# Norm weights loaded one expert earlier, down-weight decoding moved to the finishing stage, and one PSUM read moved to ScalarE in a decoder block

**Profile.** How to read it: one execution, slowest core, us unless ns; L and a number is a source line. 1 busy time by engine, 2 the same in 40 slices (tenths; PEclk the granted TensorE clock), 3 DMA queues, 4 the chain that set the end, 5 groups by cost and what they waited for, 6 DMA issues and landing times.

```text
span 1257.2 us, 13428 instructions
## 1 busy us (share of the span) xinstructions
PE 951.1 (76%) x4522; PEld 495.2 (39%) x4572; DVE 821.0 (65%) x1507; ACT 574.1 (46%) x946; POOL 301.3 (24%) x288
## 2 busy tenths in 40 slices
PE   6922533531332489998998999999899899989997
PEld 6921211210121244443453444444345344444443
DVE  5698746585569867767768776785876766753111
ACT  0047655542444474355545546545544542642220
POOL 2006622210130213312321331331232133121220
PEclk9999776775665699999999999999999999999999
DMA  9964442323211101120020002002001000100000
GB/s 335 386 138 148 159 134 63 101 92 137 85 52 49 33 18 33 45 78 13 1 84 17 1 26 76 1 13 80 9 1 51 17 1 26 43 0 26 9 1 34
DMA packets 50388, 82.28 MB, mean 65 GB/s; under 512 B 13909, under 2 KB 15061, under 8 KB 50320
## 3 DMA queue, kind: packets, MB, share of 16 engines
q1 hardware_dynamic: 42512, 68.78, 16.4%
q0 software_dynamic: 7808, 12.64, 3.6%
HBM read 77.15 MB, written 14.71 MB: 73 GB/s over the span
## 4 chain that ended last, share of the span: by engine, by line
PE 27%; DVE 21%; ACT 15%; issue 11%; POOL 1%; DMA 1%; SPq 0%; DVEq 0%; ACTq 0%; POOLq 0%
PE psum L1566 5%; PE psum L1564 5%; PE psum L1565 5%; DVE hidden L1185 4%; PE psum L1548 3%; PE psum L1549 3%; PE psum L1551 3%; ACT L1393 2%; PE psum L1584 2%; DVE sum_v L1144 2%; ACT silu L1393 2%; DVE kt L1152 2%; ACT inverse L1378 2%; DVE shared_u L1202 1%; ACT L1378 1%
## 5 line engine op out<-in xcount | busy, mean ns | idle before, releaser
L1548 PE MATMUL psum<-xh,w_gu_h 128*128 128x512 f16 x704 | 273.1, 388 | 38.9 <-DVE hidden L1185 35.6
L1549 PE MATMUL psum<-xlo,w_gu_h 128*128 128x512 f16 x704 | 273.0, 388 | 0.0
L1084 POOL TENSOR_TENSOR hidden_l<-hidden,hidden_h 128x512 f16<-128x512 f32 x88 | 108.9, 1237 | 399.2 <-ACT hidden_h L1397 399.2
L1551 PE MATMUL psum<-xh,w_gu_l 128*128 128x512 f16 x704 | 184.2, 385 | 0.0
L1185 DVE SCALAR_TENSOR_TENSOR hidden<-psum,kd,silu 128x512 f32<-128x512 f32 x88 | 65.5, 745 | 153.6 <-ACT silu L1393 153.6
L1397 ACT ACTIVATE hidden_h<-hidden 128x512 f16<-128x512 f32 x88 | 55.4, 630 | 199.4 <-DVE hidden L1185 199.4
L1566 PE MATMUL psum<-w_d,hidden_l 128*128 128x512 f16 x352 | 133.4, 379 | 1.5
L1564 PE MATMUL psum<-w_d,hidden_h 128*128 128x512 f16 x352 | 133.4, 379 | 0.0
L1565 PE MATMUL psum<-w_d,hidden_h 128*128 128x512 bf16 x323 | 122.4, 379 | 0.0
L1548 PEld LDWEIGHTS psum<-xh,w_gu_h 128*128 128x128 f16 x704 | 69.7, 99 | 130.4 <-DVE hidden L1185 46.8
L1551 PEld LDWEIGHTS psum<-xh,w_gu_l 128*128 128x128 bf16 x704 | 70.2, 100 | 87.7 <-issue 8.0
(11 more groups left out here) (293 smaller groups left out, 1674.0 us busy)
## 6 DMA issues: line engine op xcount, KB each, us to landing
arena<-in_x SPq DMA_DIRECT2D x8, 1024.0 KB, 14.7
arena<-in_xT SPq DMA_DIRECT2D x8, 1024.0 KB, 14.6
x_ring<-in_x SPq DMA_DIRECT2D x8, 1024.0 KB, 5.9
vT<-in_ctx SPq DMA_DIRECT2D x32, 256.0 KB, 2.7
out<-hidden SPq DMA_DIRECT2D x32, 256.0 KB, 2.0
slot_rows<-arena SPq DMA_DIRECT2D x8, 768.0 KB, 4.4
w_d<-in_Wd SPq DMA_DIRECT2D x6, 512.0 KB, 13.5
w_d<-in_Wg SPq DMA_DIRECT2D x2, 1024.0 KB, 10.3
```

Of the source, the lines that this page charges most:

```text
L1084: pool.tensor_tensor(hl[:, j, :], h[:, j % 2, :], hh[:, j, :], ALU.subtract).then_inc(hl_ready, 1)
L1548: pe.matmul(bank(2 * b + n), p.w_gu_h[:, k, a], xh[:, k, :], start=(k == 0), stop=False)
L1549: pe.matmul(bank(2 * b + n), p.w_gu_h[:, k, a], xlo[:, k, :], start=False, stop=False)
L1551: mm = pe.matmul(bank(2 * b + n), p.w_gu_l[:, k, a], xh[:, k, :], start=False, stop=(k == KH - 1))
```

**Timings so far.**

| stretch, us | busy PE | busy DVE | busy ACT | granted PE clock | DMA share |
|---|---|---|---|---|---|
| 180 to 302 (experts 3 to 7) | 44.24 | 82.21 | 55.58 | 0.67 | 0.27 |
| 302 to 435 (finishing stage, first iterations) | 39.54 | 90.34 | 63.66 | 0.60 | 0.25 |
| 435 to 1257.2 (feed-forward products) | 773.19 | 519.79 | 379.07 | 0.98 | 0.08 |

**Computes.**

```python
def _bitlinear(x, w, nw):
    xn = _rmsnorm(x, nw, BIT_EPS)
    xq = _ste(_act_quant(xn), xn)          # round to -128..127 by the row's largest
    wq = _ste(_weight_quant(w), w)         # round to -1, 0, 1 by the mean of |w|
    return xq @ wq

def _mlp(x, wg, wd, ng, nd):
    y = _bitlinear(x, wg, ng)
    g, u = jnp.split(y, 2, axis=-1)
    return _bitlinear(jax.nn.silu(g) * u, wd, nd)
...
x = x + _L0_attn_ref(_layernorm(x), Wg, Wd, Ng, Nd, sWg, sWd, sNg, sNd, gate_norm_w, W_gate, W_shared_gate)
x = x + _L0_xattn_ref(16, 256, 512, time_decay, time_first, _layernorm(x), ctx_2048)
x = x + _L0_ffn_ref(_layernorm(x), gate_up_packed, gate_up_scales, down_packed, down_scales)

def _L0_ffn_ref(x, gate_up_packed, gate_up_scales, down_packed, down_scales):
    w_gu = _dequant_fp4(gate_up_packed, gate_up_scales, GROUP_SIZE)     # 2816 x 512
    w_down = _dequant_fp4(down_packed, down_scales, GROUP_SIZE)         # 512 x 1408
    gate, up = jnp.split(jnp.einsum('bsh,oh->bso', x, w_gu), 2, axis=-1)
    y = jnp.einsum('bsi,hi->bsh', jax.nn.silu(gate) * up, w_down)
    return y / jnp.sqrt(jnp.mean(y * y, axis=-1, keepdims=True) + EPS)
```

**Modification.** SyncE asks for the gain of an expert's first product one iteration earlier, as soon as the buffer is free, ahead of the store; the gain of the second product likewise. The finishing stage's gains, decay and bonus vectors are loaded during the mixture stage. The load, the split and the decoding of the down weights move from the mixture's last iterations to the finishing stage's first ones, in buffers that the hidden tiles use later. The subtraction that takes the experts' rounded hidden tile out of PSUM goes from VectorE to ScalarE, and VectorE's rounding of a late weight set waits for it. The quota of decoding chunks in iterations 4 to 6 falls from 3, 3, 2 to 2, 2, 2.

```diff
     def __init__(self, z, p, words, low, high, mag, sgn):
+        self.z, self.p, self.lift = z, p, p.scale_lift
+        self.words, self.low, self.high, self.mag, self.sgn = words, low, high, mag, sgn
...
@@ mixture, SyncE
-                sp.wait_ge(gained, ST)
-                for m in range(sets.FRONT, sets.N - 1):
-                    sets.sp_load(sp, m)
-                for e in range(E):
-                    if live(e + 2):
-                        gain_of_up(e + 2)
-                        gain_of_down(e + 2)
-                    store(e)
-                    if e == 1:
+                sp.dma_start(p.gain_up[:, :], t["sNg"].unsqueeze(0).to_broadcast([P, H])).then_inc(p.gains_in, 16)
+                sp.dma_start(p.gain_down[:, :], t["sNd"].unsqueeze(0).to_broadcast([P, F])).then_inc(p.gains_in, 16)
+                with nc.allow_non_contiguous_dma(reason="columns of 4 bytes"):
+                    sp.dma_start(p.decay[:, :], t["decay"].rearrange("(k p) -> p k", p=P)).then_inc(p.vec_in, 16)
+                    sp.dma_start(p.bonus[:, :], t["bonus"].rearrange("(k p) -> p k", p=P)).then_inc(p.vec_in, 16)
+                for r in range(-2, E):
+                    if r + 4 < E:
+                        gain_of_up(r + 4)
+                    if 2 <= r + 3 < E:
+                        gain_of_down(r + 3)
+                    if r == -2:
+                        for m in range(sets.FRONT, sets.N - 1):
+                            sets.sp_load(sp, m)
+                    if live(r):
+                        store(r)
+                    if r == 1:
                         sets.sp_load(sp, sets.N - 1)
-                    if e == 5:
-                        sp.wait_ge(decoded, dec.GATE_UP_STEPS)
-                        sp.dma_start(dec.low[:, 0:5 * H], t["d_scale_rows"]).then_inc(w_in, 16)
-                        sp.dma_start(dec.words[:, 0:5 * H // 2], t["d_words"]).then_inc(w_in, 16)
...
@@ mixture, VectorE
-                chunks += [d_split] + [lambda n=n: dec.down(dve, kdec, n) for n in range(4)]
-                chunks += [lambda part=part: dec.down_tail(dve, kdec, part) for part in range(2)]
-                quota = {-2: 1, -1: 1, 0: 1, 1: 0, 2: 0, 3: 0, 4: 3, 5: 3}
+                quota = {-2: 1, -1: 1, 0: 1, 1: 0, 2: 0, 3: 0, 4: 2, 5: 2, 6: 2}
...
                     if late(r + 5):
+                        dve.wait_ge(q2T_ready, 2 * r + 2)
                         sets.dve_round(dve, r + 5, set_total(r + 5))
-                    if live(r):
-                        quantised_hidden(r)
...
@@ mixture, ScalarE
+                def quantised_hidden(e):
+                    act.wait_ge(q2T_psum, e + 1)
+                    wait(act, down_done, e * ST)
+                    if late(e + 5):
+                        act.wait_ge(sets.total, e + 6)
+                    flat = q2T[:, :, :, :].rearrange("p j k c -> p (j k c)")
+                    act.activation(flat[:, 0:512], bank(6), ACT.Copy, bias=-ROUND).then_inc(q2T_ready, 1)
+                    act.activation(flat[:, 512:768], bank(7)[:, 0:256], ACT.Copy, bias=-ROUND).then_inc(q2T_ready, 1)
...
                     if live(r + 1):
                         gate(r + 1)
+                    if live(r):
+                        quantised_hidden(r)
                     if late(r + 4):
                         sets.act_sign(act, r + 4)
...
@@ finishing stage, SyncE
                 load_x(0)
-                sp.dma_start(gain_up[:, :], t["sNg"].unsqueeze(0).to_broadcast([P, H])).then_inc(gains_in, 16)
-                sp.dma_start(gain_down[:, :], t["sNd"].unsqueeze(0).to_broadcast([P, F])).then_inc(gains_in, 16)
-                with nc.allow_non_contiguous_dma(reason="columns of 4 bytes"):
-                    sp.dma_start(decay[:, :], t["decay"].rearrange("(k p) -> p k", p=P)).then_inc(vec_in, 16)
-                    sp.dma_start(bonus[:, :], t["bonus"].rearrange("(k p) -> p k", p=P)).then_inc(vec_in, 16)
+                sp.dma_start(dec.low, t["d_scale_rows"]).then_inc(p.w_in, 16)
+                sp.dma_start(dec.words, t["d_words"]).then_inc(p.w_in, 16)
                 for g in range(1, SLOTS_X):
                     load_x(g)
...
@@ finishing stage, VectorE
                         factors_down(s)
+                    if i == -2:
+                        dec.down(dve, kdec, 1)
+                    if i == -1:
+                        dec.down(dve, kdec, 3)
                     for step in range(KI):
...
                         mean(f, 0)
+                    if i == -3:
+                        dec.down(dve, kdec, 0)
+                    if i == -2:
+                        dec.down(dve, kdec, 2)
                     if live(n):
                         shared_qT(n, 0)
...
                             low(w, 2 * m - 1)
+                        if i == -1 and m == 2:
+                            dec.down_tail(dve, kdec, 0)
+                            dec.down_tail(dve, kdec, 1)
                         if live(f):
                             mean(f, m)
...
                 dve.wait_ge(vec_ready, 6)
+                dve.wait_ge(p.w_in, 64)
+                dec.split(dve, kdec, 1, 5 * H)
                 for i in range(-3, R + 1):
                     iteration(i)
...
@@ finishing stage, ScalarE
                     b = j % 2
+                    if g == 0 and j == 0:
+                        act.wait_ge(p.decoded, dec.GATE_UP_STEPS + dec.DOWN_STEPS)
                     act.wait_ge(gu_done, g * KI + j + 1)
```

More of the change, by code:

```diff
@@ L153, with __init__ @@
     GATE_UP_STEPS = 3 + 4 * 5
[L155 to L163, removed]
+    DOWN_STEPS = 3 + 4 * 5 + 8 + 3
+    def __init__(self, z, p, words, low, high, mag, sgn):
+        self.z, self.p, self.lift = z, p, p.scale_lift
+        self.words, self.low, self.high, self.mag, self.sgn = words, low, high, mag, sgn
     def split(self, dve, k, which, cols):
@@ L242, in build_mixture @@
         onehot = tail.bitcast(BF16).rearrange("p (a n q) -> p a n q", a=2, n=NT)
+        xg = sb("xg", [P, RING, ST, H], F32)
         cols = [a[:, 0:NT * S].bitcast(BF16).rearrange("p (n c s) -> p n c s", n=NT, c=2)
-                for a in (dec.mag, dec.sgn)]
-        xg = sb("xg", [P, RING, ST, H], F32)
+                for a in (dec.mag, xg[:, RING - 1, :, :].rearrange("p j h -> p (j h)").bitcast(I32))]
         nr = sb("nr", [P, RING, ST, 2], F32)
@@ L295, in build_mixture @@
         x_in, xT_in = [sem(f"mix_x_in{s}") for s in range(XS)], [sem(f"xT_in{s}") for s in range(XS)]
-        w_in, small_in, gate_ready = sem("w_in"), sem("small_in"), sem("gate_ready")
+        w_in, small_in, gate_ready = p.w_in, sem("small_in"), sem("gate_ready")
         made, maxed, step, const = sem("made"), sem("maxed"), sem("step"), sem("const")
@@ L304, in build_mixture @@
         shifted, expd = sem("shifted"), sem("expd")
-        decoded = sem("decoded")
         gain_up_in = [sem("gain_up_in0"), sem("gain_up_in1")]
@@ L466, in _ @@
                 k = Chain(dve, step)
-                kdec = Chain(dve, decoded)
+                kdec = Chain(dve, p.decoded)
                 def statistics(g):
@@ L670, in factors_up @@
                                       ALU.mult, ALU.mult).then_inc(den_ready, 1)
[L672 to L677, removed]
                 def gain_hidden(e):
@@ L983, in build_finish @@
         q2T = sb("shared_q2T", [P, G, KF, P], BF16)
-        gain_up = sb("gain_up", [P, H], F32)
-        gain_down = sb("gain_down", [P, F], F32)
+        gain_up, gain_down, decay, bonus = p.gain_up, p.gain_down, p.decay, p.bonus
         sf = sb("shared_factors", [P, 12, G], F32)
-        decay = sb("decay", [P, KH], F32)
-        bonus = sb("bonus", [P, KH], F32)
+        flat = lambda a, first, count: a[:, :, :].rearrange("p k n -> p (k n)").bitcast(I32)[:, first:first + count]
+        words, scales = 5 * H // 2, 5 * H // 2
+        dec = Decoder(z, p, flat(hh, 0, words), flat(hh, words, scales).bitcast(F16), flat(hl, 0, scales).bitcast(F16),
+                      flat(hl, scales, 3 * H // 2), flat(hl, scales + 3 * H // 2, 3 * H // 2))
         lift = sb("lift", [P, 2, KH], F32)
@@ L992, in build_finish @@
         na, nx = Norm(z, sb, sem, "norm_k", 1.0), Norm(z, sb, sem, "norm_x", X_SCALE)
-        vec_in, vec_ready, cleared, gains_in = (
-            sem("vec_in"), sem("vec_ready"), sem("rows_cleared"), sem("gains_in"))
+        vec_in, gains_in = p.vec_in, p.gains_in
+        vec_ready, cleared = sem("vec_ready"), sem("rows_cleared")
         combined, combining = sem("combined"), sem("combining")
@@ L1345, in iteration @@
                             combine(s, m + 1)
+                kdec = Chain(dve, p.decoded, dec.GATE_UP_STEPS)
                 k = Chain(dve, vec_ready, 2)
@@ L1668, in __init__ @@
         self.rstd, self.shift, self.r_bit = (self.norms[:, :, n] for n in range(3))
+        self.scale_lift = sb("scale_lift", [P, 2], F32)
+        self.gain_up = sb("gain_up", [P, z.H], F32)
+        self.gain_down = sb("gain_down", [P, z.F], F32)
```

(10 more changed lines are left out.)

**Effect.** Change in run time: -3.6%.

The kernel after takes 1213.29 us, median of 4 runs (1212.25 to 1214.76), against 1258.25 us before: a ratio of 0.9643, with a 95% interval of 0.9625 to 0.9662. That is 45 us less, inside the range, and 8.5 us more than the forecast sum of 36.5 us.

The account below looks back on a forecast made before the run. The prediction took VectorE to bound the experts' loop, busy or waiting at the gain multiply. Its terms summed as 29 + 8.5 + 3 + 1 - 5 = 36.5 us saved, giving 1222 us, range 1204 to 1240.

Parts of the forecast that it names:

- VectorE's wait for the gain is what a gain asked for ahead removes, and not all of it comes back: Experts' loop: asking a whole expert ahead removes VectorE's 44.0 us of waits over five experts, but not all is gained.
- 29 us from the loop: Experts' loop: the gain from asking for norm gains a whole expert ahead, counted as 29 us of 44.0 us waits.
- gives nothing by itself; it joins that same loop: Experts' loop: moving the rounded tile's PSUM read from VectorE to ScalarE was claimed to gain nothing by itself.
- 15 us an expert, and 18 where a weight set is rounded: Experts' loop: spacing once it closes over ScalarE and TensorE, against measured spacings of 20 to 28 us.
- 8.5 us for VectorE's decoding behind the last rows: Loop's end: without VectorE's down-weight decoding until 300.55 us, the stage ends 8.5 us earlier, store included.
- 3 us for factors that waited behind it: Loop's end: 3 us gained from factors that no longer wait behind decoding.
- 1 us gained at its start: Finishing stage: the 6.27 us bonus load leaves the chain, but the weights' split waits for 1.25 MB: 1 us gained.
- 5 lost to the tail of the down weights: Finishing stage: the 6 us tail stands ahead of the next group's norm, whose keys TensorE needs: 5 us lost.
- The way to a slower kernel that was named: Loop keeps its spacing, bound by ScalarE; all 21 us of decoding fall on finishing stage's chain: about 1267 us; slower 0.04.

**Why the prediction was right in its direction and short in its size.**

**The main cause.** The 45 us come from a ring of waits in the experts' loop, which was cut in two places. Before, SyncE asked for an expert's norm gain only behind the store of an earlier expert; VectorE's gain multiply waited for it (44.0 us idle in five experts); behind the multiply in VectorE's program stood the read of another expert's hidden tile out of PSUM; on that read waited TensorE's down product (60.8 us in eight experts), on the product the rows, on the rows the store, and on the store the next gain. With the gains asked for ahead alone the kernel took 1227.0 us, 31 less; with the PSUM read on ScalarE alone 1236.2 us, 22 less; with both 1216.9 us, 41 less, 12 short of the sum of the two, since they cut the same ring. The rest of the change (the decoding of the down weights moved, the finishing stage's vectors loaded ahead, the new quota of chunks) adds the last 4 us; its three parts were not run apart. TensorE's granted clock averaged 0.69 in the loop before and 0.73 after, between its levels of 1.2 and 2.4 GHz, and TensorE was busy there for 48.4 and 46.6 us, so a faster clock is at most a small part of it.

**Right: VectorE's wait for the gain is what a gain asked for ahead removes, and not all of it comes back.** The forecast was 29 us from the loop. With the gains alone asked for ahead, the loop (the stretch between the gain multiplies of experts 2 and 7) took 84.9 us instead of 115.2: 30.3 us less, of 44.0 us of idle time. The rest turned into other waits: for the PSUM read the down product still waited 27.1 us. The Trainium skill, "DMA: Bandwidth & Descriptors", section "Rules for kernel authors", tells to issue a DMA early and to wait for its semaphore late, so that its fixed setup overlaps with compute. The trace agrees: with expert 5's load asked for 27.5 us ahead instead of 5.3, no wait is left before its multiply. The loads' own time was not all of the wait, though: from request to multiply the five loads took 5.5, 9.6 (behind a weight set's load), 5.3, 5.1 and 5.7 us, together 31.2; at least 12.8 of the 44.0 us went by before the request, while SyncE waited for the store ahead of it.

**Wrong: the step that the PSUM read's move "gives nothing by itself; it joins that same loop".** Alone it took 22 us off the time; in its profiled execution the loop was 17.4 us shorter and the loop's end (from the gain multiply of expert 7 to the finishing stage's first load) 6.2. On top of the gains it still took 6.1 and 6.3. The read itself is short, 1.1 us on VectorE and 1.0 on ScalarE; the step did not ask what stood ahead of it in VectorE's program: the gain multiply with its wait, the norm factors and the rounding of a weight set. On ScalarE it stands ahead of the sign work of that iteration and of the next rounding of rows, and ScalarE sat idle before it for 3.7 us in all, until the transposes or the sum of a weight set were done. In the whole change the down product waited 8.0 us for it instead of 60.8.

**Mis-sized: the spacing of the experts.** The forecast put the loop without the gain's wait at 15 us an expert, and 18 where a weight set is rounded. Measured in the whole change: 13.8, 13.4, 16.3 and 16.7 us with a set, 18.8 us in the iteration with decoding chunks and no set. The term of 29 us for the loop measured 36.3 us (115.2 - 78.9), 30.3 from the gains and 6.1 from the PSUM read. The spacings missed to both sides, and the forecast counted nothing for the read, so that 29 came so near to the 30.3 of the gains alone is partly luck.

**Mis-sized: what the loop's end brings.** Forecast were 8.5 us for VectorE's decoding behind the last rows and 3 us for factors that waited behind it, 11.5 in all. The stretch became 14.5 us shorter (50.1 to 35.6): 6.3 by the PSUM read and 8.3 by the decoding's move with it (43.9 to 35.6). With the read gone from VectorE the engine no longer stops for it while it decodes, and its lag behind the last rows was 8.2 us instead of 11.75; where the other 2.7 of the 6.3 us lay was not traced. The 3 us for the factors can't be told apart: ScalarE's waits for them were 15.4 us in all with gains and PSUM read changed, and 8.4 in the whole change.

**Right in sign: the finishing stage gives some us back.** Forecast were 1 us gained at its start and 5 lost to the tail of the down weights, 4 in all. The stage takes 960.1 us, where the four kernels that leave it as it was took 952.4 to 955.8: 4.4 to 7.7 us are lost. The 1 us gained is not shown: the gain multiply starts 12.08 us into its stage, and 12.20 to 13.13 in those four. The first feed-forward product starts 139.4 us into it (133.9 to 135.1), the keys of the next group 146.8 (141.1 to 142.2), so about 5 us later, as forecast. The wait named for that, the keys, is one of two: the product itself first waits for shared hidden tiles that the tail delays. With the tail moved behind those tiles the product started 5.9 us earlier, TensorE waited 6.20 us for the keys instead, and the kernel took 1213.6 us: the keys do hold the end. A place for the tail that delays neither was not tried.

**The way to a slower kernel that was named** was a loop that keeps its spacing, bound by ScalarE, with all 21 us of decoding on the finishing stage's chain, 1267 us. ScalarE was in fact busy for 99.51 of the 130.38 us from 120 us to the stage's end, which leaves room, and the finishing stage became 4.4 to 7.7 us longer and not 21.

**What to carry to other kernels.**

Follow a wait round until it comes back to itself: here a load's wait held a multiply, the multiply an unrelated read behind it in the same engine's program, and the read, over product and store, the next load. An instruction of 1 us is priced by what stands ahead of it in its engine's program and by who waits for it, not by its own time; two cuts of one ring don't add up. When a delay is moved out of the way of the wait that the profile names, look for a second wait of the same length behind it.

**What the runs showed of the hardware.**

The same read out of PSUM is a little shorter on ScalarE: 128x512 took 0.597 us there and 0.684 on VectorE, 128x256 0.378 and 0.415. The Trainium skill, "VectorE: DVE Perf Modes", section "The TRN2 errata — SBUF-src ops pay a fixed extra latency per instruction", has a table of cycles from which 0.57 and 0.66 us follow as estimates for 512 elements (172 + 512 cycles at 1.2 GHz, 120 + 512 at 0.96 GHz). The measured times are 0.03 us longer each, and the difference between the engines agrees. It is 0.12 us an expert, about 1 us in all, and so no part of the explanation.
